# Spreading norm statistics, reordering the last operand turns, and loading x behind the modulation chunks

### What does this kernel compute?

```python
mod = (silu(c) @ wmod).reshape(4, 6, 1, 512)
sa, ca, ga, sb, cb, gb = (mod[:, i] for i in range(6))
ga, gb = (sign(g) * maximum(abs(g), 0.25) for g in (ga, gb))   # the sign of 0 counts as +1
h = layernorm(x) * (1 + ca) + sa
x = x + ga * attention(h, wq, wk, wv, wo)       # rotary, causal, window 128, softmax
h = layernorm(x) * (1 + cb) + sb
x = x + gb * ffn(h, W_base, b_base, W_router, A, B)  # base matmul + top-2 LoRA experts
```

### What was edited?

Three edits. The statistics of sequences 2 and 3 move from the first half of group `norm`, two to a query block, to the group before it (`stats`), one to a query block over both halves; the aggregation, seed, steps and offsets of the root spread over query blocks of `norm`, from its first on. The turns of the last group are put in another order, W and b by turns, the first of them one place later. The load of the first sequence of x becomes four loads of one tile each, issued after the two modulation chunks. The loop of ordinary groups in the first pair is one iteration shorter.

```diff
-SPARE = ["i0", "i1"] + LROWS[2] + LROWS[3] + ["i2", "i3", "a0", "a1", "W0", "W1", "W2", "W3", "b0", "b1", "b2", "b3", "A", "R", "LB",
-                                           "a2", "a3"]
+SPARE = (["i0", "i1"] + LROWS[2] + LROWS[3]
+         + ["i2", "i3", "a0", "a1", "W0", "b0", "W1", "b1", "W2", "b2", "W3", "b3", "A", "R", "LB", "a2", "a3"])
...
-               ("last", 0, 0, 0): "W0", ("last", 0, 0, 1): "W1", ("last", 0, 1, 0): "W2", ("last", 0, 1, 1): "W3",
-               ("last", 0, 2, 0): "b0", ("last", 0, 2, 1): "b1", ("last", 0, 3, 0): "b2", ("last", 0, 3, 1): "b3",
-               ("last", 1, 0, 0): "A", ("last", 1, 0, 1): "R", ("last", 1, 1, 0): "LB", ("last", 1, 1, 1): "a2",
-               ("last", 1, 2, 0): "a3"}
+               ("last", 0, 0, 1): "W0", ("last", 0, 1, 0): "b0", ("last", 0, 1, 1): "W1", ("last", 0, 2, 0): "b1",
+               ("last", 0, 2, 1): "W2", ("last", 0, 3, 0): "b2", ("last", 0, 3, 1): "W3", ("last", 1, 0, 0): "b3",
+               ("last", 1, 0, 1): "A", ("last", 1, 1, 0): "R", ("last", 1, 1, 1): "LB", ("last", 1, 2, 0): "a2",
+               ("last", 1, 2, 1): "a3"}
...
+        x0_loaded = [sem(f"x0_loaded{t}") for t in range(QB)]
...
             emit(0, 0, "first0")
-            with eng.Fori(1, HKV - 2) as G:
+            with eng.Fori(1, HKV - 3) as G:
                 emit(G, 0, "")
+            emit(HKV - 3, 0, "stats")
             emit(HKV - 2, 0, "norm")
...
-                sp.dma_start(acc[:, 0:QB, :], x_rows[:, 0:QB, :]).then_inc(x_loaded[0], 16)
                 for j in range(2):
                     sp.dma_start(wm[j][:, :, :], wmod_k[:, :, j, :]).then_inc(wm_loaded[j], 16)
+                for t in range(QB):
+                    sp.dma_start(acc[:, t, :], x_rows[:, t, :]).then_inc(x0_loaded[t], 16)
...
+                        elif t < QB:
+                            dve.wait_ge(x0_loaded[t], 16)
...
-                            if kind == "norm" and b == 0:
-                                stats_of(PAIR * QB + 2 * r, PAIR * QB + 2 * r + 1)
+                            if kind == "stats":
+                                stats_of((PAIR + b) * QB + r, (PAIR + b) * QB + r + 1)
...
-                            if kind == "norm" and b == 0:
-                                stats_of(PAIR * QB + 2 * r + 1, PAIR * QB + 2 * r + 2)
-                            if kind == "norm" and (b, r) == (1, 0):
+                            if kind == "norm" and (b, r) == (0, 0):
                                 aggregate(PAIR * QB, TILES)
+                            if kind == "norm" and (b, r) == (0, 1):
                                 rsqrt_seed(PAIR * QB, TILES)
+                            if kind == "norm" and (b, r) in ((0, 2), (0, 3), (1, 0)):
                                 rsqrt_step(PAIR * QB, TILES)
                             if kind == "norm" and (b, r) == (1, 1):
-                                rsqrt_step(PAIR * QB, TILES)
-                                rsqrt_step(PAIR * QB, TILES)
                                 offsets(PAIR * QB, TILES)
```

More of the change, by code:

```diff
@@ L1097, in gate_rows @@
                     if name[0] == "i" and r == 0:
-                        dve.wait_ge(x_loaded[b], 32)
+                        dve.wait_ge(x_loaded[b], 32 if b > 0 else 16)
                     nc.vector.tensor_tensor(acc[:, t, :], spare, acc[:, t, :], ALU.mult).then_inc(ready, 1)
```

### What does the profiler show before the change?

The page is one execution under the profiler, slowest core; times in us unless marked ns, Lnnn a source line. Parts: engine busy times, 40 slices in busy tenths (PEclk is TensorE's granted clock), DMA queues, the critical chain, the costliest instruction groups (busy, mean ns, idle before and its releaser), DMA issues.

```text
span 1480.4 us, 22542 instructions
## 1 busy us (share of the span) xinstructions
PE 1433.7 (97%) x7364; PEld 1186.9 (80%) x7364; DVE 1057.1 (71%) x1770; ACT 801.3 (54%) x2120; POOL 740.0 (50%) x646
## 2 busy tenths in 40 slices
PE   6899999999999999999999999999999999988998
PEld 4688888888888887778888888888888888877787
DVE  6777677667776768877777776777676677876764
ACT  3555555655555555466555555555555555555441
POOL 4554645555455545456555654555555645543021
PEclk9999999999999999999999999999999999999999
DMA  9401010101001010100201010100101010100011
GB/s 351 159 1 43 30 43 28 43 28 43 28 0 43 28 43 30 43 30 29 80 21 44 29 44 29 43 28 18 52 0 43 28 43 29 44 1 1 1 57 57
DMA packets 48696, 64.16 MB, mean 43 GB/s; under 512 B 5742, under 2 KB 22254, under 8 KB 48636
## 3 DMA queue, kind: packets, MB, share of 16 engines
q1 hardware_dynamic: 48636, 63.41, 13.2%
HBM read 59.21 MB, written 4.19 MB: 43 GB/s over the span
## 4 chain that ended last, share of the span: by engine, by line
PE 71%; DVE 9%; ACT 7%; issue 6%; POOL 6%; DMA 1%; SPq 0%; DVEq 0%; POOLq 0%; ACTq 0%
PE rings L434 26%; PE p_w L644 18%; PE p_s L441 11%; PE p_o L620 5%; POOL kT_lo L1392 3%; PE p_o L629 3%; PE p_t L472 3%; ACT p_s L741 3%; POOL swap L1388 2%; DVE nmax L1052 1%; ACT swap L728 1%; DVE p_s L1050 1%; ACT swap L727 1%; PE rings L585 1%; PE rings L566 1%
## 5 line engine op out<-in xcount | busy, mean ns | idle before, releaser
L434 PE MATMUL rings<-hT,wq_s_hi 128*128 128x512 f32 x1024 | 324.8, 394 | 1.8 <-issue 1.0
L1388 POOL TENSOR_TENSOR swap<-swap,tab 128x512 f32<-128x512 f32 x129 | 167.2, 1296 | 259.6 <-ACT swap L728 259.6
L741 ACT ACTIVATE p_s<-p_s,nmax 128x128 f32<-128x128 f32 x512 | 174.5, 341 | 170.5 <-DVE nmax L1052 170.4
L1041 DVE TENSOR_TENSOR rot<-rot,swap 128x512 f32<-128x512 f32 x160 | 182.7, 1142 | 62.5 <-POOL swap L1388 56.8
L434 PEld LDWEIGHTS rings<-hT,wq_s_hi 128*128 128x128 f32 x1024 | 188.3, 189 | 37.6 <-DVE rot L1036 1.6
L644 PE MATMUL p_w<-wo_s_hi,oT_hi 128*128 128x512 f32 x512 | 213.3, 417 | 3.4 <-DVE oT_lo L1193 1.6
L644 PE MATMUL p_w<-wo_s_hi,oT_lo 128*128 128x512 f32 x512 | 202.4, 395 | 0.0
L644 PE MATMUL p_w<-wo_s_lo,oT_hi 128*128 128x512 f32 x512 | 201.3, 393 | 0.0
L434 PE MATMUL rings<-hT,wq_s_lo 128*128 128x512 f32 x512 | 200.4, 392 | 0.0
L732 ACT CAST q_hi<-rot 128x512 fp32r<-128x512 f32 x128 | 79.6, 622 | 197.3 <-DVE rot L1041 196.6
L1036 DVE TENSOR_TENSOR rot<-rings,tab 128x512 f32<-128x512 f32 x160 | 110.5, 691 | 65.8 <-ACT swap L728 63.9
(11 more groups left out here) (226 smaller groups left out, 3219.2 us busy)
## 6 DMA issues: line engine op xcount, KB each, us to landing
wq_in<-in_L_attn_wq SPq DMA_DIRECT2D x16, 1024.0 KB, 5.5
wo_in<-in_L_attn_wo SPq DMA_DIRECT2D x16, 1024.0 KB, 5.1
acc<-in_L_attn_x SPq DMA_DIRECT2D x8, 1024.0 KB, 7.9
wm<-in_L_wmod SPq DMA_DIRECT2D x6, 1024.0 KB, 13.7
wk_in<-in_L_attn_wk SPq DMA_DIRECT2D x16, 256.0 KB, 5.8
wv_in<-in_L_attn_wv SPq DMA_DIRECT2D x16, 256.0 KB, 6.1
out<-rot SPq DMA_DIRECT2D x8, 256.0 KB, 2.0
out<-yo SPq DMA_DIRECT2D x8, 256.0 KB, 2.0
```

What stands on the lines that cost most here:

```text
L434: mm = pe.matmul(dst[:, :], lhs, hT[b_next][rhs][:, k, :], start=(at == 0), stop=(at == MM - 1))
L741: nc.scalar.activation(p_s[:, h, 0:P], p_s[:, h, 0:P], ACT.Exp, bias=nmax[:, h:h + 1], accum_out=rsum[:, h:h + 1]).then_inc(exped, 1)
L1041: nc.vector.tensor_tensor(rot[par][:, :], rot[par][:, :], swap[par][:, :], ALU.add).then_inc(rope_sum, 1)
L1388: nc.gpsimd.tensor_tensor(swap[par][:, :], swap[par][:, :], sin, ALU.mult).then_inc(sin_done, 1)
```

### How long did it take before?

| what | before |
|---|---|
| median of 3 runs | 1482.58 us (1482.27 to 1484.75) |
| the profiled execution, its time and span | 1482.14 us, 1480.4 us |
| TensorE matmul, busy | 1433.7 us (97%) |
| VectorE (DVE) | 1057.1 us (71%) |
| ScalarE (ACT) | 801.3 us (54%) |
| GpSimd (POOL) | 740.0 us (50%) |
| shares of the chain that ended last | PE 71%, DVE 9%, ACT 7%, issue 6%, POOL 6% |

### What was predicted before the run?

TensorE is 97% busy, but VectorE decides at the head of each half group, where its small operations add to the time. Sum: 1482.6 - 3.0 (norm) - 1.2 (end) + 0.2 (start) = 1478.6 us, range 1475.4 to 1481.6.

### Did it help?

The changed kernel takes 1474.15 us (median of 5 runs, 1472.85 to 1474.5) against 1482.27 us before (median of 5, 1478.73 to 1484.75).

A forecast was written before the change was run, and what follows sets the result against it.

The forecast's parts named there:

- The norm: Group `norm`, head of second half: spreading the root gives 4.5 us back, about 1.5 us lost again, net 3.0 us.
- two statistics that stay exposed in the group before: Of eight statistics moved to `stats`, about 0.62 us each, only those at the heads of the halves should show.
- the rest of the root: Group `norm`: the remainder of the about 1.5 us lost, for the aggregation and the step, beside two exposed statistics.
- The end: Last group: two VectorE pieces leave, the first weight block at the head and LoRA block's 0.61 us; 1.2 us less.
- W0's low part at the head of the last group: Last group's head: the first weight block leaves it, one of two pieces that together give 1.2 us.
- LB's low part in front of the next turn: Last group: the LoRA block's VectorE rest of 0.61 us leaves the chain of waits before the next transpose.
- The start: Kernel start: modulation chunks come about 2.6 us earlier, x's last tile at about 13.1; net 0.2 us later.
- the arms: Kernel start, x's norm and modulation columns: norm ends near 18.6, columns ended before at 18.49; one's gain lost on the other.

### Why was the prediction half right: the wait behind an operation was priced as the operation?

**The main cause.** The kernel is 8 us faster because TensorE no longer waits for short VectorE work that stood in one place: the root of the later norms, and low parts that keep the one spare PSUM bank occupied. With only the statistics and root moved the kernel took 1476.97 us (ratio 0.9964), with only the new order of the turns 1481.11 us (0.9986); the product is 0.9950, the whole change measured 0.9947: 1474.15 us against 1482.27, 8 us less, where 4 us less were forecast. A stretch in what follows is the time from the start of one query block's score matmuls to the start of the next block's.

**The norm: the gain was right, the sum came out by luck.** The forecast was 4.5 us back, because the root of the later norms no longer stands in one place, and 1.5 us lost, net 3.0. In the trace the stretch that held the root went from 15.90 to 10.76 us, 5.14 less, and the four stretches before it from 41.84 to 43.56 us, 1.72 more; with the statistics' new place the two groups gave 3.5, and 3.3 with these edits alone. With aggregation, seed and first step put back together at the same place, and the statistics left where the change put them, the stretch took 15.71 us again and the four before it 41.20. So the root is the cause: together it costs 4.95 us, spread over six places 2.4. The net is near the forecast, but the loss is not made of what the forecast said. It put most of the 1.5 us on two statistics that stay exposed in the group before (1.24 us) and left some 0.3 for the rest of the root. That group grew by 0.15 us only, the statistics' move gave 0.6 us in the four stretches, and the spread root cost 2.4 us there. That two wrong sizes add up to about 1.5 is luck.

The price of the root has two parts that the forecast did not tell apart: TensorE's waiting, and its lower clock behind it. This is the kernel before, its timeline there:

```profile
606.43 1.30 POOL L1392 TENSOR_TENSOR q_lo<-rot,q_hi 128x512 fp32r<-128x512 f32 x1
...
606.52 1.23 DVE L998 TENSOR_SCALAR nwi<-nwt 128x8 int32<-128x8 int32 x1
...
607.69 1.28 POOL L1406 TENSOR_TENSOR wk_s_lo<-wk_in,wk_s_hi 128x512 fp32r<-128x512 f32 x1
...
607.79 1.21 DVE L999 TENSOR_SCALAR nwt<-nwt 128x8 f32<-128x8 f32 x1
...
608.94 1.28 POOL L1406 TENSOR_TENSOR wv_s_lo<-wv_in,wv_s_hi 128x512 fp32r<-128x512 f32 x1
...
609.11 1.14 DVE L1005 TENSOR_TENSOR nwt<-rstd 128x8 f32<-128x8 f32 x1
...
615.76 0.73 PE L434 MATMUL rings<-hT,wk_s_hi 128*128 128x512 f32 x2 [3.24 <-DVE rot L1036]
...
617.68 0.63 PE L644 MATMUL p_w<-wo_s_lo,oT_hi 128*128 128x512 f32 x1
```

Three operations on eight numbers a lane took 1.14 to 1.23 us, where others of their kind took 0.17; each ended within 0.03 us of the end of an operation of GpSimd. Together they make some 3.1 of the 5.06 us that VectorE spent on this part of the root. With the whole root one block later, beside one such GpSimd operation, one operation took 1.23 us and the next ones, with GpSimd idle, 0.17. In the kernel before, TensorE then stood idle for 3.24 us, and of its next matmuls some took 0.63 instead of 0.39 us. Of the 5.14 us, 3.24 are this idle time; the other 1.90 are the same number of matmuls taking 12.66 instead of 10.76 us. Windows of the kernel before show the clock (PEclk is the third value from the end), here and in the last group:

```profile
616.80:620.20 3.40, 3.40 (x11) 2.78 (x10) 2.83 (x4) 1.28 (x3) 3.33 (x3) 0.51 0.00 0
```

```profile
1374.50:1378.00 3.50, 3.44 (x17) 3.44 (x18) 0.70 (x2) 1.36 (x3) 0.00 (x0) 0.51 0.00 0
```

Both ran at the lower level of 1.2 GHz, the second behind a wait for the spare bank.

The Trainium skill (SBUF — State Buffer, section "Who interferes with whom") says that a VectorE instruction with two SBUF inputs contends with a GpSimd instruction that reads SBUF, and that one in a two-port mode contends with GpSimd too. The trace agrees for the first, with 1.14 us for a product of two SBUF inputs; whether the two others of 1.2 us, which have one such input, ran in a two-port mode no run here shows. The Trainium skill (TensorE: Matmul & The Clock Gate, section "What's actually happening") says that the lower rate is the default and that activity releases it; the trace agrees in so far as 0.51 came behind idle time.

**The end: the term that failed.** The forecast took two VectorE operations of 0.61 us off the chain, 1.2 us: W0's low part at the head of the last group, and LB's low part in front of the next turn. The two stretches in question lost 2.84 and 2.17 us. The step that failed is the price: not the operation counts but the turn behind it, which waits for the bank that the operation frees. While it waited TensorE did nothing else: 2.2 us in front of W1's turn and 2.0 us in front of a2's, the second followed by the lower clock. With W0's operation put back at the head, and no turn waiting behind it, the stretch grew by 0.56 us only, about the price that the forecast gave it; with LB and a2 put back as a pair, by 2.56 us, and the 2.0 us wait and the lower clock were back.

Some 1.9 us of these 5.0 were given back in the same group: a turn that now waits for a gate row's copy on ScalarE (0.65 us more than the wait it replaces), scores that wait 0.7 us for VectorE, and a second turn in one block of the second half, which the first stretch had lost; a stretch between the two was 0.48 us shorter. In the two profiled runs the term came to 3.65 us, which is the better part of what the forecast missed; timed alone it was 2.1 us, 0.6 to 3.4, an interval that still holds the forecast's 1.2. The mechanism is shown, the size is not settled: from the start of the last group to the end the kernel before took 173.49 us, a kernel with the norm's edits alone 173.70, and the five kernels traced with this order, or with W0's turn alone moved in it, 169.84 to 172.68.

**The start: no effect that shows.** The forecast was 0.2 us later because the arms change places. They did: the norm ended at 18.22 us, and the columns had ended at 18.49. Two kernels without this edit came to their first scores 0.26 and 0.44 us earlier than the kernel before, so the 0.45 us of the changed one is no gain that can be shown, and a loss of 0.2 us could not be seen either.

**What stays open.** Clock stretches that no edit explains move single runs: the kernel before lay between 1479.11 and 1486.02 us in 14 runs. The norm is the firmer part: its two groups took 3.3 to 3.5 us less in all four traces with the spread root and the old or new order of turns, and of the 5.3 us timed alone 1.5 lay ahead of these groups in the profiled run, 1.0 of them a lower clock in the first group that run did not have. The end gave 0.8 to 3.65 us by the traces and 2.1 timed. So how much of the 8 us is owed to the end, and how much to clock stretches that fell otherwise, stays open by some 2 us, and the range of the forecast, 1475.4 to 1481.6, was too narrow for that spread besides.

### What carries over to other kernels?

Where engines hand one buffer around, price an operation by the wait of the instruction behind it, not by its own duration: look for the row of the engine that stands idle, which says what release it waited for, and put a release that comes late (two engines, low part) and one that comes early by turns. Spread a chain of small VectorE operations over several places instead of looking for one free place: here the root cost 4.8 to 5 us in either place where much or all of it stood together, and 2.4 us in six pieces. A stall of TensorE can also cost what the clock loses behind it (1.9 of 5.14 us here), so look at the granted clock of the stretch that follows.

### What was not expected of the hardware?

In the kernel before, TensorE's idle times of 2.0 and 3.2 us were each followed by a stretch at the lower clock; an idle time of 2.2 us, in front of W1's turn, was not (granted 1.00). The second half of the last group, third to fourth block, was granted 0.86 before the change, 0.86 with the norm edits alone and 0.83 with LB and a2 paired again, in all three behind a 2.0 us wait for LB's low part; without that wait it was granted 1.00 in the changed kernel, 1.00 with the new order alone, and 0.97 to 1.00 in three more. The 2.2 us wait that stays in the changed kernel's first half was followed by full clock in that profile and in two others, and by 0.89 with LB and a2 paired and in both kernels with the root put together, where nothing around it was edited: such stretches are part of the spread between runs.
